# Selective scan: first block's chain in halves, and convolution taps regrouped over the units

## The diff under test

The first block's front is written in halves: the convolution of a half waits for its own taps alone, SiLU reads each half from its PSUM bank with the bias, x_proj waits half by half, and softplus runs on each half with its sums regrouped on VectorE. VectorE copies block 1's turned activations; ScalarE copies those of blocks 2 and 3 behind the front of block 0, and TensorE turns them behind the first projections. Seven warming products ahead of the taps become one. ScalarE makes the last bf16 part of B and C of block 0. In the loop the taps of the convolution for half 0 of block `b + 2` stand at units 11 (one), 12 (one) and 13 (two), those for half 1 at 14 (one), 15 (two) and 0 (one), where half 0's stood at 12 and 13 and half 1's at 0 and 1, two each (block 1's half 1 keeps units 0 and 1 of block 0). In units 14 and 15 of block 2 stand three warming products each. Some waits of later blocks count one less, since block 0 no longer gives those signals.

```diff
-FIRST_USES, FRONT_USES = "v0 v1 xr d0 d1 p2 p3".split(), "v1 xr d0 d1".split()
+FIRST_USES, FRONT_USES = "v0 v1 xr d0 d1 p2 p3".split(), "xr d0 d1".split()
...
-        uses = []
+        uses = [("v1", 1)]
         for b in range(NB):
             uses += [(u, b + 1) for u in FRONT_USES if b + 1 < NB]
             uses += [("out", b - 1)] if b > 0 else []
             uses += [(u, b + 1) for u in ("p2", "p3") if b + 1 < NB]
-            uses += [("v0", b + 2)] if b + 2 < NB else []
+            uses += [(u, b + 2) for u in ("v0", "v1") if b + 2 < NB]
...
-                pe.wait_ge(taps_made, 2)
+                pe.wait_ge(taps_made, c + 1)
...
-                pe.wait_ge(conv_silued, b + 1)
+                pe.wait_ge(conv_silued, b)
                 pe.wait_ge(*before("xr", b))
                 for c in range(2):
+                    if b == 0:
+                        pe.wait_ge(read_out, c + 1)
...
                 pe.wait_ge(c_copied, m)
+                pe.wait_ge(norm.copied, 2)
...
                 pe.wait_ge(y_made, 2 * (m // NS))
+                pe.wait_ge(norm.copied, NB)
...
-            g.keep_busy(Eb[0], 7)
-            for c in range(2):
+            def spread_diagonal(c):
                 pe.wait_ge(diagonal_made, CONV * (c + 1))
                 nc.tensor.matmul(Eb[c][:, :], ones[:, :], diagonal[:, c, :, :].rearrange("p q k -> p (q k)"), start=True, stop=True).then_inc(*spread_taps.inc())
+
+            g.keep_busy(Eb[0], 1)
+            spread_diagonal(0)
             norm.turn(0)
+            spread_diagonal(1)
             convolve(0, 0, (3, 2, 1, 0))
             convolve(0, 1, (3, 2, 1, 0))
+            rows(0)
             norm.turn(1)
-            norm.turn(2)
-            norm.turn(3)
-            rows(0)
             project_dt(0, 0)
             project_dt(0, 1)
             project(0, 2)
             project(0, 3)
-            convolve(1, 0, (3, 2, 1, 0))
-            pe.wait_ge(norm.copied, NB)
+            norm.turn(2)
+            norm.turn(3)
+            convolve(1, 0, (3, 2))
             pe.wait_ge(selected, 1)
             spread_b(0)
             spread_c(0)
+            convolve(1, 0, (1, 0))
             for m in range(M):
                 b, n = m // NS, m % NS
                 if m + 1 < M:
                     spread_b(m + 1)
                     spread_c(m + 1)
                 if b + 1 < NB:
-                    if n in (0, 1):
-                        convolve(b + 1, 1, (3, 2) if n == 0 else (1, 0))
+                    if n == 0 or (b == 0 and n == 1):
+                        convolve(b + 1, 1, ((3, 2), (1, 0))[n] if b == 0 else (0,))
                     if n == 3:
                         rows(b + 1)
                     if n in (5, 6):
...
                     project_out(b - 1)
                 if b + 1 < NB and n in (9, 10):
                     project(b + 1, n - 7)
-                if b + 2 < NB and n in (12, 13):
-                    convolve(b + 2, 0, (3, 2) if n == 12 else (1, 0))
+                if b + 2 < NB and n in (11, 12, 13):
+                    convolve(b + 2, 0, {11: (3,), 12: (2,), 13: (1, 0)}[n])
+                if b + 2 < NB and n in (14, 15):
+                    convolve(b + 2, 1, (3,) if n == 14 else (2, 1))
+                if b + 2 == NB and n in (14, 15):
+                    pe.wait_ge(read_out, 4 * b + 8)
+                    g.keep_busy(g.ps[7], 3)
...
+            def first_low():
                 dve.wait_ge(mid_back, 1)
                 nc.vector.tensor_tensor(mid[:, :], bcf[:, :], mid[:, :], ALU.subtract).then_inc(*low_made.inc())
-                dve.wait_ge(low_made, 1)
-                nc.vector.tensor_copy(BC[64:96, blk(0)], mid[:, :]).then_inc(*bc_low.inc())
-
-            def first_dt():
-                dve.wait_ge(one_plus, 1)
-                nc.vector.scalar_tensor_tensor(ee[:, :, :], uu[:, :, :], -1.0, ee[:, :, :], ALU.add, ALU.subtract).then_inc(*rests_made.inc())
-                dve.wait_ge(log_made, 1)
-                dve.wait_ge(rests_made, 1)
-                nc.vector.tensor_tensor(lu[:, :, :], lu[:, :, :], ee[:, :, :], ALU.subtract).then_inc(*logs_made.inc())
-                dve.wait_ge(logs_made, 1)
-                dve.wait_ge(dt_read, 4)
-                nc.vector.tensor_tensor(dt[:, :, blk(0)], dt[:, :, blk(0)], lu[:, :, :], ALU.add).then_inc(*dt_made.inc())
+
+            def first_rests(c):
+                dve.wait_ge(first_one, c + 1)
+                nc.vector.scalar_tensor_tensor(ee[:, c, :], uu[:, c, :], -1.0, ee[:, c, :], ALU.add, ALU.subtract).then_inc(*first_rest.inc())
+
+            def first_parts(c):
+                dve.wait_ge(first_rest, c + 1)
+                dve.wait_ge(dt_read, 2 * c + 2)
+                nc.vector.tensor_tensor(dt[:, c, blk(0)], dt[:, c, blk(0)], ee[:, c, :], ALU.subtract).then_inc(*first_part.inc())
+
+            def first_dt(c):
+                dve.wait_ge(first_part, c + 1)
+                dve.wait_ge(first_log, c + 1)
+                made = first_dt_made if c == 0 else dt_made
+                nc.vector.tensor_tensor(dt[:, c, blk(0)], dt[:, c, blk(0)], lu[:, c, :], ALU.add).then_inc(*made.inc())
+
+            def first_dtx():
+                dve.wait_ge(first_dt_made, 1)
                 dve.wait_ge(dt_made, 1)
-                dve.wait_ge(conv_silued, 1)
+                dve.wait_ge(read_out, 2)
                 nc.vector.tensor_tensor(dtx[:, :, blk(0)], dt[:, :, blk(0)], xi[:, :, blk(0)], ALU.mult).then_inc(*dtx_made.inc())
+
+            def copy_turned():
+                dve.wait_ge(norm.turned, 2)
+                nc.vector.tensor_copy(g.xnT[:, blk(1)], norm.banks[1][:, :]).then_inc(*norm.copied.inc())
...
             norm.statistics(0)
+            norm.apply(0)
+            make_taps(0)
             norm.statistics(1)
-            make_taps(0)
-            norm.apply(0)
             make_taps(1)
...
             select()
+            copy_turned()
             first_split()
-            first_dt()
+            first_rests(0)
+            first_low()
+            first_parts(0)
+            first_dt(0)
+            first_rests(1)
+            first_parts(1)
+            first_dt(1)
+            first_dtx()
...
+            def first_conv(c):
+                act.wait_ge(conv_made, c + 1)
+                nc.scalar.activation(xi[:, c, blk(0)], bank(f"v{c}", 0)[:, :], ACT.Silu, bias=w["conv_b"][:, c:c + 1]).then_inc(*read_out.inc())
...
+            def first_softplus(c):
+                act.wait_ge(dt_projected, c + 1)
+                nc.scalar.activation(ee[:, c, :], bank(f"d{c}", 0), ACT.Abs, bias=w["dt_b"][:, c:c + 1]).then_inc(*dt_read.inc())
+                act.wait_ge(dt_read, 2 * c + 1)
+                nc.scalar.activation(ee[:, c, :], ee[:, c, :], ACT.Exp, scale=-1.0).then_inc(*first_e.inc())
+                act.wait_ge(first_e, c + 1)
+                nc.scalar.activation(uu[:, c, :], ee[:, c, :], ACT.Copy, bias=1.0).then_inc(*first_one.inc())
+                nc.scalar.activation(dt[:, c, blk(0)], bank(f"d{c}", 0), ACT.Relu, bias=w["dt_b"][:, c:c + 1]).then_inc(*dt_read.inc())
+                act.wait_ge(first_one, c + 1)
+                nc.scalar.activation(lu[:, c, :], uu[:, c, :], ACT.Ln).then_inc(*first_log.inc())
...
-            for c in range(2):
+            def make_diagonal(c):
                 for q in range(CONV):
                     nc.scalar.activation(diagonal[:, c, q, :], g.ident[:, :], ACT.Copy, scale=w["conv_w"][:, c, q:q + 1]).then_inc(*diagonal_made.inc())
+
+            make_diagonal(0)
+            norm.deviation(0)
+            make_diagonal(1)
             nc.scalar.activation(negA[:, :, :], w["A_log"], ACT.Exp).then_inc(*A_exped.inc())
-            norm.deviation(0)
+            norm.copy(0)
             norm.deviation(1)
-            norm.copy(0)
             norm.deviation(2)
             norm.deviation(3)
             nc.scalar.preload_act_table(ACT.Silu)
-            read_conv(0, 0)
-            read_conv(0, 1)
-            silu_conv(0)
-            norm.copy(1)
+            first_conv(0)
+            first_conv(1)
             nc.scalar.preload_act_table_set("natural_log_exp_and_others")
-            norm.copy(2)
             copy_rows(0)
-            read_dt(0, 0)
-            read_dt(0, 1)
-            exponential(0)
-            logarithm(0)
-            norm.copy(3)
+            first_softplus(0)
+            first_softplus(1)
+            split_low(0)
             read_in(0, 2)
             read_in(0, 3)
             decay(0)
             copy_c(0)
             read_conv(1, 0)
+            act.wait_ge(norm.copied, 2)
+            norm.copy(2)
+            norm.copy(3)
             for m in range(M):
                 b, n = m // NS, m % NS
                 if m + 1 < M and n + 1 < NS:
                     decay(m + 1)
                     copy_c(m + 1)
                 if b + 1 < NB:
-                    if n == 1:
+                    if n == (1 if b == 0 else 0):
                         read_conv(b + 1, 1)
```

(19 more changed lines are left out.)

## The program it belongs to

```python
def _selective_scan(xs, dt, Bm, Cm, A_log, Dparam):
    A = -jnp.exp(A_log.astype(jnp.float32))

    def step(states, inp):
        x_t, dt_t, B_t, C_t = inp
        states = states * jnp.exp(dt_t[:, :, None] * A) + dt_t[:, :, None] * B_t[:, None, :] * x_t[:, :, None]
        y = jnp.einsum('bdn,bn->bd', states, C_t)
        return (states, y)
    ...
    return jnp.swapaxes(ys, 0, 1) + xs * Dparam
b, l, _ = x.shape
xr = x @ in_proj_w
xi, res = (xr[..., :D_INNER], xr[..., D_INNER:])
xc = jnp.swapaxes(xi, 1, 2)
xc = jax.lax.conv_general_dilated(xc, conv_w, window_strides=(1,), padding=[(D_CONV - 1, 0)], dimension_numbers=('NCH', 'OIH', 'NCH'), feature_group_count=D_INNER)
xc = xc + conv_b[None, :, None]
xi = jax.nn.silu(jnp.swapaxes(xc, 1, 2))
x_dbl = xi @ x_proj_w
delta = x_dbl[..., :DT_RANK]
Bm = x_dbl[..., DT_RANK:DT_RANK + D_STATE]
Cm = x_dbl[..., DT_RANK + D_STATE:]
dt = jax.nn.softplus(delta @ dt_proj_w + dt_proj_b)
y = _selective_scan(xi, dt, Bm, Cm, A_log, Dparam)
y = y * jax.nn.silu(res)
return y @ out_proj_w
...
x = x + _L1_attn_a_ref(_layernorm(x, axis=-1), L1_attn_a_in_proj_w, ...)
```

## Where the time went without the edit

| | |
|---|---|
| time, median of 3 runs | 2903.32 us (2901.58 to 2903.39) |
| profiled execution, its own time / its span | 2908.08 us / 2906.8 us |
| PE busy over the span | 2726.4 us (94%) |
| DVE busy over the span | 2482.6 us (85%) |
| ACT busy over the span | 2064.6 us (71%) |
| POOL busy over the span | 923.3 us (32%) |
| stretch 2010 to 2048, 38 us (end of the block before, front of block 0) | PE 31.89, DVE 20.70, ACT 23.31, POOL 2.21 us busy |
| stretch 2112 to 2176, 64 us (scan loop) | PE 54.11, DVE 57.31, ACT 45.46, POOL 49.24 us busy |

### One profiled run, no edit

One profiled execution on the slowest core, in us unless ns is written; L12 is line 12 of the kernel. 1 busy time (PEld: TensorE's weight loads), 2 busy tenths in 40 slices (PEclk: granted clock), 3 DMA queues, 4 the chain that ended last, 5 costly groups with the idle time before them and its releaser, 6 DMA issues.

```text
span 2906.8 us, 57742 instructions
## 1 busy us (share of the span) xinstructions
PE 2726.4 (94%) x22953; PEld 1245.9 (43%) x22957; DVE 2482.6 (85%) x3268; ACT 2064.6 (71%) x3910; POOL 923.3 (32%) x1052
## 2 busy tenths in 40 slices
PE   8999999999999989999999999999887799878899
PEld 3222222235666622222222366665233365467655
DVE  8999999987777699999999877776889956899744
ACT  6999999987666579999999766664867424745232
POOL 1000000014454410000000135453677564299810
PEclk8999999999999999999999999999999999989999
DMA  2000000000000010000000000000000000000000
GB/s 96 5 17 17 17 17 17 17 6 5 2 2 1 2 55 11 17 16 16 15 17 16 13 1 2 2 2 29 0 1 0 11 1 1 0 1 1 1 1 15
DMA packets 29148, 33.61 MB, mean 12 GB/s; under 512 B 13195, under 2 KB 23438, under 8 KB 28622
## 3 DMA queue, kind: packets, MB, share of 16 engines
q1 hardware_dynamic: 28878, 29.92, 3.6%
HBM read 17.58 MB, written 7.34 MB: 9 GB/s over the span
## 4 chain that ended last, share of the span: by engine, by line
PE 68%; DVE 18%; ACT 9%; issue 3%; POOL 2%; DMA 0%; SPq 0%; DVEq 0%; POOLq 0%; PEldq 0%; ACTq 0%
PE banks L402 16%; PE banks L385 11%; PE banks L378 6%; DVE max_parts L533 5%; PE banks L1136 3%; PE banks L2175 2%; PE banks L1111 2%; PE banks L2160 2%; PE banks L2162 2%; ACT probs L653 2%; PE banks L1154 2%; PE banks L1044 2%; DVE banks L3026 2%; DVE state_keys L3023 2%; DVE banks L3028 2%
## 5 line engine op out<-in xcount | busy, mean ns | idle before, releaser
L533 DVE TENSOR_REDUCE max_parts<-banks 128x2 f32<-128x1024 f32 x1024 | 1170.5, 1217 | 10.7 <-PE banks L378 9.5
L653 ACT ACTIVATE probs<-banks 128x512 f32<-128x512 f32 x2048 | 1085.8, 600 | 55.6 <-PE banks L385 29.0
L385 PE MATMUL banks<-q_parts,k_parts 51*128 51x512 bf16 x2048 | 654.9, 385 | 7.6 <-ACT probs L653 2.8
L402 PE MATMUL banks<-probs,v_heads 128*9 128x256 f32 x8032 | 634.2, 387 | 7.9 <-ACT pv_copy L664 2.0
L378 PE MATMUL banks<-k_parts,q_parts 48*128 48x512 bf16 x2048 | 595.9, 386 | 8.1 <-DVE max_parts L533 5.1
L725 POOL CAST neg_max_parts<-neg_max 128x8 bf16<-128x8 f32 x64 | 12.9, 202 | 1116.8 <-DVE neg_max L538 1116.8
L385 PEld LDWEIGHTS banks<-q_parts,k_parts 51*128 51x128 bf16 x2048 | 151.9, 94 | 483.3 <-ACT probs L653 414.2
L402 PEld LDWEIGHTS banks<-probs,v_heads 128*9 128x9 f32 x8032 | 121.5, 89 | 378.1 <-issue 340.3
L1709 POOL TENSOR_TENSOR state_times_c<-state,c_row 128x1024 f32<-128x1024 f32 x63 | 148.1, 2355 | 90.4 <-ACT c_row L2025 54.6
L2346 ACT ACTIVATE silu_a<-banks 128x512 f32<-128x512 f32 x80 | 47.7, 597 | 163.0 <-PE banks L2160 162.8
L1903 DVE TENSOR_TENSOR_SCAN state<-banks,state_carry,state 128x512 f32<-128x512 f32 x128 | 157.3, 1270 | 6.6 <-ACT banks L2020 4.5
(11 more groups left out here) (529 smaller groups left out, 5000.6 us busy)
## 6 DMA issues: line engine op xcount, KB each, us to landing
outT_half<-pv_copy SPq DMA_DIRECT2D x248, 16.0 KB
prob_sums<-pv_copy SPq DMA_DIRECT2D x248, 2.0 KB
q_scratch<-qk_parts SPq DMA_DIRECT2D x8, 384.0 KB, 3.4
k_scratch<-qk_parts SPq DMA_DIRECT2D x8, 384.0 KB, 2.5
k_parts<-k_scratch SPq DMA_DIRECT2D x28, 96.0 KB
q_parts<-q_scratch SPq DMA_DIRECT2D x28, 96.0 KB
q_parts<-neg_max_rows SPq DMA_DIRECT2D x128, 3.0 KB
ffn_weights<-moe SPq DMA_DIRECT2D x1, 1928.0 KB, 7.9
```

The costliest lines, as they stand in the source:

```text
L385: nc.tensor.matmul(bank("exp", n, x)[:, :], K[p % 2][half_of(x, ROWS + PARTS), tile(t)], Q[p % 2][half_of(x, ROWS + PARTS), blk(j)], start ...
L402: i = nc.tensor.matmul(PVb[group:group + VD, cols], V[:, t + k, 2 * (s // NB) + x, :], PT[:, (n + k) % RING, x, cols], start=(t == 0 and c ...
L533: nc.vector.tensor_reduce(mxp[s % 2][:, :, u // NB, u % NB], Mb[m % 2].rearrange("p (x k) -> p x k", x=2), AX.X, ALU.max).then_inc(*maxed. ...
L653: nc.scalar.activation(PT[:, n % RING, x, :], bank("exp", n, x)[:, :], ACT.Exp, scale=float(HD) ** -0.5).then_inc(*exped.inc())
```

## Timing with the edit

The kernel needs nearly the same time, 0.48% less.

| | before | after |
|---|---|---|
| time, median | 2903.39 us (5 runs, 2901.58 to 2906.2) | 2891.45 us (5 runs, 2887.79 to 2892.42) |
| profiled execution, its own time / its span | 2908.08 / 2906.8 us | 2891.85 / 2890.6 us |
| front of block 0 | 29.90 us | 24.14 us |
| scan loop | 259.29 us | 249.87 us |

The ratio is 0.9952 with a 95% interval of 0.9938 to 0.9965, which is 13.9 us less (10.2 to 18.0); the two medians lie 11.9 us apart. The forecast was 6.9 us less.

What follows compares the result with a forecast made beforehand. VectorE was taken to bound the kernel in the scan loop, with a serial chain ahead of it. The terms -5.4 + 1.0 - 2.5 = -6.9 us gave 2896.4 us, with a range of 2891.0 to 2901.0 us.

Steps and rivals of the forecast that it cites:

- The front, forecast at 5.4 us: Serial chain over TensorE, ScalarE and VectorE ahead of the scan loop; loop starts near 2042.8, not 2048.23, 5.4 us earlier.
- The start of the convolution: Head of the front: without waiting for the second half's taps, the first convolution starts at 2023.1, not 2025.34.
- ScalarE's copy of the rows from which dt is projected: In the front: copies of blocks 1 and 2 leave ScalarE ahead of it; put at 2032.3, 4.3 us earlier.
- the end of the logarithm: In the front: after ten half-width activations, 0.8 us more on ScalarE, it ends about 2040.5, not 2044.11.
- the loop's start: End of the front: a half-width sum and product replace three whole-width operations; near 2042.8, 5.4 us earlier.
- The 1.0 us given back: Loss of one microsecond: lower TensorE clock after fewer warming products, and block 2 and 3 copies delaying ScalarE at loop start.
- The loop, forecast at 2.5 us: Scan loop: moved taps shorten VectorE's waits; only 2.5 us of 15.6 us counted, since GpSimd stays slow.
- GpSimd itself stays as slow as it was: Scan loop: the reason given for counting only 2.5 us of VectorE's 15.6 us of waits.
- the fuller TensorE: Block boundaries: taps moved ahead keep TensorE busy while GpSimd is late; priced within the loop's 2.5 us.
- the shorter way from the spread to the last sum: Block boundaries: moved taps take two taps from between the spreads and last sum; priced within the 2.5 us.
- the 15.6 us of waits: VectorE's loop waits before: 7.2 us for spread B rows, 4.5 for decay, 3.9 for last sum of states.
- The strongest way to slower: Taps in a block's last units delay sums and spreads, low clock stretches first convolution to 14 us: 2910 us; slower 0.04.

## Afterwards

### Why the prediction was right in its direction and wrong in its size

The forecast was 6.9 us less, made of 5.4 for the front, 1.0 given back, and 2.5 in the loop. Measured were 13.9 us less by the ratio (11.9 by the medians), with two causes: the chain ahead of the loop is 5.8 us shorter (29.90 us before, 24.14 after), and VectorE, which bounds the loop, waits less in it. In the one trace of each kernel it waits 8.8 us less; by the times the loop's part is worth less than that, as told below. Most of the loop's gain comes at the two boundaries between blocks where taps were moved: there TensorE's clock no longer falls, one tap less stands ahead of the last sum of states, and ScalarE reads the convolution earlier. Stage by stage, in the traced executions:

- **The front, forecast at 5.4 us: right, 5.76 measured.** The start of the convolution was put 2.2 us earlier and came 2.4 earlier against the end of the stage before; ScalarE's copy of the rows from which dt is projected 4.3 and 4.6; the end of the logarithm 3.6 and 4.1; the loop's start 5.4 and 5.8. With the front alone changed the same 5.8 us appeared, so it does not hang on the loop. Five traces of other kernels with this front give 24.13 to 24.15 us.
- **The 1.0 us given back, to a lower clock after fewer warming products and to copies on ScalarE: it did not come.** The clock was granted in full (1.00 from 2018 to 2030) although six of seven warming products were gone, and the first convolution took 7.08 us where it had taken 7.09. A low stretch came later (0.59 from 2034 to 2038), as it did in the kernel before (0.58 from 2040 to 2044). The copies of blocks 2 and 3 delayed no scan: the first two products of the loop start 3.68 us apart, where they had started 3.69 us apart.
- **The loop, forecast at 2.5 us because "GpSimd itself stays as slow as it was": this is the step that failed.** The stage gained 9.4 us in the traces. GpSimd did stay as slow, at 2.35 us a product in both. But its lateness cost little by itself: where TensorE stood idle for it for 2.20 us and the clock held, at the last boundary of the kernel without the warming products in block 2, VectorE waited for nothing. What cost was the idle TensorE behind it, whose clock fell to 1.2 GHz, so that the next sums took 3.66 us and not 1.98 and VectorE waited 1.97 us for the spread of the B rows. The forecast had named both effects, the fuller TensorE and the shorter way from the spread to the last sum, and priced them together at a sixth of the 15.6 us of waits. It also said that two taps leave the way from the spreads to the last sum; the change takes away one of the two, worth 0.86 us at a boundary.

The experiments, one trace each, price the effects one by one at an inner block boundary. With the front new, the taps old and useless products in their place, VectorE's wait for the B rows fell from 1.98 to 0.30 us: 1.7 us from the clock. With two taps and not one between the spread and the last sum, the wait for that sum was 1.57 us and not 0.71: 0.86 us from the place of the taps. With ScalarE's read of the convolution one unit later, the wait for the decay was 1.44 us and not 0.93: 0.5 us. That makes 3.0 us, and one block took 64.81 us before and 61.79 after. The forecast had no term for that earlier read. Two such boundaries are 6.1 us. At the third, where no taps were moved, the wait of 1.62 us for the B rows also went, and it was gone without the warming products there too, so nothing shows that the change took it away. Three units earlier a wait of 0.26 us grew to 1.25, at a granted clock of 0.57, so block 2 gained only 0.4 us of waits.

The Trainium skill (TensorE: Matmul & The Clock Gate, "Part 1: The HAM clock gate") says that "the default state is throttled, and activity releases the throttle". The trace of the kernel before agrees: the clock fell after a stretch in which TensorE was busy 1.88 of 4 us, and was back at 1.00 in the stretch behind the busy one. An idle stretch does not bring the fall each time: in the kernel without the warming products of block 2 the clock stayed at 1.00 after a stretch with TensorE busy 1.80 of 4 us.

What stays open is the rest. Of the loop's 9.4 us, 2.1 us are two waits that before had at 2069 and 2134, at a low clock, and that the kernel with the front alone changed did not have either; one trace of each does not say whether the front's earlier start or chance took them away. With the old front and the loop's part of the change the first of the two was there again, at 1.06 us; of six traces with the new front, one has a wait there, of 0.79 us. The second stands in three of those six, at 1.06, 1.06 and 1.07 us. And by the times the loop's part is smaller than in the traces: alone it took off 5.5 us (2.9 to 8.1), where its stage gained 9.1 in the trace, and the full change took off 4.3 us more than the front alone (13.9 and 9.6, with intervals that overlap). The front alone, in turn, took off more than its 5.8 us. In four of its nine executions it was 12 us under the kernel before, at a higher mean granted clock (0.984 to 0.985, against 0.978 to 0.981 in the other five); none of the four was traced. So part of what the traces put down to the moved taps may in some executions come with the new front alone. The kernel before was traced in an execution of 2908.08 us, 4.7 above the median of its five runs (2903.39), so its loop may have been one of its slower ones, though 19 later executions of it lay between 2901.59 and 2910.19; there is one trace of it.

The strongest way to slower, with the taps at the end of a block delaying sums and spreads and a low clock doubling the first convolution to 14 us, did not show: that convolution took 7.08 us, and the sum behind the two taps of unit 15 still waited 0.49 us for GpSimd.

### What to carry to other kernels

Where an engine that is not the bottleneck waits for a slow one and then takes almost twice as long for the same products (3.66 and not 1.98 us here), price the low clock as well as the wait: look for the same instruction at two durations and the granted clock beside it. Moving real work into such an idle stretch gains twice, by the clock and by the work that no longer stands where the path is tight. For each wait at a boundary, ask which work is queued ahead of its releaser, on every engine, since an earlier read on ScalarE here gave 0.5 us that the forecast had no term for.

### What was unexpected of the hardware

- The clock's fall is not fixed by the instruction stream. The full change and the same kernel without the warming products of block 2 are alike up to the end of block 2. From about 15 us into the loop the one without them was granted 0.68 over 4 us (2058 to 2062) and VectorE then waited 0.79 us for the B rows; the other, from 2056.55 to 2060.55, was granted 1.00 and waited for nothing. The same page of the Trainium skill (TensorE: Matmul & The Clock Gate, "Part 1: The HAM clock gate") calls the number of products that run at the lower clock when a kernel starts "run-variable", the same kernel giving 6, 11 or 14; these two traces show such a difference for a fall in the middle of one.
- An idle stretch of 2.2 us ahead of the last sums of a block brought the clock down in the kernel before, at 0.57 over 4 us, and did not at the third boundary of the kernel without the warming products of block 2, where the sums took 1.98 us.
- The stage ahead of the scan, the same in all kernels, ended between 2016.38 and 2021.59 in eight traces, 5.2 us apart, which is more than most of the effects looked for here; times between marks of one stage repeated to 0.02 us in the front.
- With the front alone changed, the nine times lie in two groups, 2894.65 to 2895.10 and 2899.11 to 2902.04. The first group had the higher mean granted clock (0.984 to 0.985, against 0.978 to 0.981). No trace of it was taken, so where in the program the two part is not known.
